# Taking the magic number off batch 0 on TensorE, and reordering units 0 and 7, in a gated attention and mixture-of-experts block

**Trace summary.** One profiled execution on the slowest core, in us unless ns is written; L12 is line 12 of the kernel. 1 busy time (PEld: TensorE's weight loads), 2 busy tenths in 40 slices (PEclk: granted clock), 3 DMA queues, 4 the chain that ended last, 5 costly groups with the idle time before them and its releaser, 6 DMA issues.

```text
span 174.1 us, 2351 instructions
## 1 busy us (share of the span) xinstructions
PE 154.7 (89%) x708; PEld 123.0 (71%) x709; DVE 123.0 (71%) x258; ACT 105.0 (60%) x225; POOL 81.0 (47%) x102
## 2 busy tenths in 40 slices
PE   0033979999999999999999999999999999999991
PEld 0022447777888788778888888878888888888880
DVE  0999883897779989998788776943476655544553
ACT  2588843578669699765755534884664444454530
POOL 4350653245773565535445444363565554444410
PEclk9999999999999999999999999999999999999998
DMA  4599910000399998223321125303899100000003
GB/s 130 134 403 400 402 72 0 2 4 4 122 244 223 315 400 327 62 90 89 92 92 43 64 81 204 101 0 94 250 249 332 73 4 0 0 0 2 0 0 121
DMA packets 11488, 22.74 MB, mean 131 GB/s; under 512 B 1986, under 2 KB 3010, under 8 KB 11476
## 3 DMA queue, kind: packets, MB, share of 16 engines
q1 hardware_dynamic: 10900, 22.07, 39.6%
q10 hardware_dynamic: 576, 0.52, 1.0%
HBM read 21.51 MB, written 1.09 MB: 130 GB/s over the span
## 4 chain that ended last, share of the span: by engine, by line
PE 79%; DVE 8%; ACT 4%; POOL 2%; issue 2%; DMA 2%; DVEq 1%; POOLq 0%
PE bank L1127 49%; PE bank L1232 4%; PE bank L1236 4%; PE bank L1234 4%; PE bank L1233 4%; PE bank L1239 4%; PE bank L1240 4%; DMA x<-xs 2%; ACT xc L440 1%; ACT cw L432 1%; POOL rstd L337 1%; PE bank L1101 1%; DVE amax_x L758 1%; PE bank L1249 1%; POOL x L343 1%
## 5 line engine op out<-in xcount | busy, mean ns | idle before, releaser
L349 POOL TENSOR_TENSOR w_lo<-w_raw,w_hi 128x512 fp32r<-128x512 f32 (+1 forms) x34 | 42.8, 1259 | 58.8 <-ACT w_hi L510 52.8
L1127 PE MATMUL bank<-h_hi,w_hi 128*128 128x512 f32 x130 | 51.6, 397 | 0.4 <-DVE silu L865 0.3
L1127 PE MATMUL bank<-h_hi,w_lo 128*128 128x512 f32 x130 | 50.7, 390 | 0.0
L1127 PE MATMUL bank<-h_lo,w_hi 128*128 128x512 f32 x130 | 50.7, 390 | 0.0
L531 ACT ACTIVATE a_hi<-bank 128x512 fp32r<-128x512 f32 (+1 forms) x34 | 20.3, 598 | 31.1 <-DVE bank L878 30.5
L355 POOL TENSOR_TENSOR w_lo<-w_raw,w_hi 128x256 fp32r<-128x256 f32 x33 | 24.7, 748 | 14.1 <-ACT w_hi L514 14.0
L878 DVE TENSOR_TENSOR bank<-silu,bank 128x512 f32<-128x512 f32 x32 | 22.3, 696 | 11.4 <-PE bank L1127 9.3
L887 DVE TENSOR_TENSOR a_lo<-bank,a_hi 128x512 fp32r<-128x512 f32 x32 | 22.0, 689 | 10.6 <-ACT a_hi L531 10.3
L1127 PEld LDWEIGHTS bank<-h_hi,w_hi 128*128 128x128 f32 x130 | 24.4, 188 | 6.1 <-issue 1.0
L1127 PEld LDWEIGHTS bank<-h_hi,w_lo 128*128 128x128 f32 x130 | 24.4, 188 | 5.2
L1127 PEld LDWEIGHTS bank<-h_lo,w_hi 128*128 128x128 f32 x130 | 24.4, 188 | 4.8
(11 more groups left out here) (161 smaller groups left out, 211.3 us busy)
## 6 DMA issues: line engine op xcount, KB each, us to landing
w_raw<-w_full SPq DMA_DIRECT2D x32, 384.0 KB, 8.0
mix_b<-rows_dram SPq DMA_DIRECT2D x8, 256.0 KB, 6.8
out_t<-fin SPq DMA_DIRECT2D x4, 256.0 KB, 2.1
mix_b<-rows_dram SPq DMA_DIRECT2D x4, 224.0 KB, 6.6
mix_b<-rows_dram SPq DMA_DIRECT2D x4, 192.0 KB, 6.2
mix_b<-rows_dram SPq DMA_DIRECT2D x4, 160.0 KB, 6.0
x<-xs SPq DMA_DIRECT2D x2, 256.0 KB, 6.7
cw<-ctx_t SPq DMA_DIRECT2D x2, 256.0 KB, 7.1
```

Of the source, the lines that this page charges most:

```text
L349: nc.gpsimd.tensor_tensor(w_lo[:, n % 2, 0:cols], w_raw[:, n % RING, 0:cols], w_hi[:, n % 2, 0:cols].bitcast(F32), ALU.subtract).then_inc( ...
L1127: last = nc.tensor.matmul(out, w[k][a], x_of[k][b], start=(start and k == 0 and i == 0), stop=(stop and k == blocks - 1 and i == 2))
```

**Old kernel.**

| | before |
|---|---|
| median of 3 runs | 176.09 us (176.09 to 176.16) |
| the profiled execution: its time, its span | 175.86 us, 174.1 us |
| TensorE products, busy | 154.7 us (89%), 708 |
| VectorE, busy | 123.0 us (71%), 258 |
| ScalarE, busy | 105.0 us (60%), 225 |
| GpSimd, busy | 81.0 us (47%), 102 |
| GpSimd, low part of 128x512 weights, mean | 1259 ns, 34 times |
| GpSimd, low part of 128x256 weights, mean | 748 ns, 33 times |
| the chain that ended last, share by engine | TensorE 79%, VectorE 8%, ScalarE 4%, GpSimd 2% |
| granted TensorE clock, mean | 0.997 |

**Task.**

```python
# x: 4 x 256 x 256 (1024 tokens of 256), fp32
y = layernorm(x)
xq = quantise y to float8_e4m3 by blocks of 1 x 128, and scale back
wq = quantise ctx (4 x 256 x 256) to float8_e4m3 by blocks of 128 x 128, and scale back
x = x + tanh(g_xattn) * einsum('emk,enk->emn', xq, wq)
h = layernorm(x)
top 4 of 8 experts by softmax(h @ gate_w.T), their weights made to sum to 1
moe = sum over the chosen e of weight_e * ((silu(h @ wg_e.T) * (h @ wu_e.T)) @ wd_e.T)   # 176 rows each
shared = sigmoid(h @ shared_gate_w.T) * ((silu(h @ swg.T) * (h @ swu.T)) @ swd.T)        # 704 rows
out = x + tanh(g_ffn) * (moe + shared)
```

**Change tried.** The rounded x of batch 0 is no longer made by VectorE: it adds the magic number only, and TensorE forms the transposed difference as two fp32 products into the same PSUM tile, the sum times the identity and `xe` (magic number less a constant) times minus the identity. ScalarE's copy takes off the constant by its bias. The copy stands behind the magic number of batch 1's context. The low part of unit 0's weights is made in two halves, gate first, up after the second layer norm; one keep-clock product less is issued ahead of the first products. At unit 7, VectorE's `acts(7)` goes ahead of `exponents_ctx(2)`, and ScalarE's `high_a(7)` ahead of `magic_ctx(2, 2)`.

```diff
@@ gpsimd
-            nc.gpsimd.tensor_copy(eye_b[:], eye[:]).then_inc(consts, 1)
+            nc.gpsimd.tensor_copy(eye_b[:], eye[:])
+            nc.gpsimd.tensor_scalar(minus_eye[:], eye[:], -1.0, None, ALU.mult).then_inc(consts, 1)
...
+            def low_first(which):
+
+                cols = slice(which * KC * P, (which + 1) * KC * P)
+                pool.wait_ge(gu_hi_done, 1)
+                nc.gpsimd.tensor_tensor(w_lo[:, 0, cols], w_raw[:, 0, cols], w_hi[:, 0, cols].bitcast(F32), ALU.subtract)\
+                    .then_inc(gate_lo_done if which == 0 else gu_lo_done, 1)
...
             pool.wait_ge(cq_ready[1], 1)
-            low_gu(0)
+            low_first(0)
             residual_sum_0()
             low_gate_w()
             inverse_std1(0)
             inverse_std1(1)
             pool.wait_ge(y2_ready, 2)
+            low_first(1)
             weights(0)
@@ scalar
             def copy_xqt(b):
                 a.wait_ge(xqt_psum, b + 1)
-                nc.scalar.activation(xqt[:, b], qt_view(b), ACT.Copy).then_inc(xqt_ready, 1)
+                if b == 0:
+                    nc.scalar.activation(xqt[:, b], QT[b][:].rearrange("p (k t) -> p k t", k=KC), ACT.Identity, bias=least[:])\
+                        .then_inc(xqt_ready, 1)
+                else:
+                    nc.scalar.activation(xqt[:, b], qt_view(b), ACT.Copy).then_inc(xqt_ready, 1)
...
             magic_x(1, 2)
+            magic_ctx(1, 1)
             copy_xqt(0)
-            magic_ctx(1, 1)
             high_gu(0)
...
             middle(7)
+            high_a(7)
             magic_ctx(2, 2)
-            high_a(7)
             front(8)
@@ vector
+            def sum_with_magic_x(b, magics):
+
+                flat = "p j k c -> p (j k c)"
+                v.wait_ge(magic_done, magics)
+                nc.vector.scalar_tensor_tensor(xc[:, tile_slice(b)].rearrange(flat), xe[:, tile_slice(b)].rearrange(flat), LEAST,
+                                               xc[:, tile_slice(b)].rearrange(flat), ALU.add, ALU.add).then_inc(xq_ready, 1)
...
             scales_x(1, max_1)
-            round_by_magic_x(0, 1)
+            sum_with_magic_x(0, 1)
...
             low_a(6)
+            acts(7)
             exponents_ctx(2)
-            acts(7)
             exponents_x(2)
@@ tensor
+            def transpose_less_magic(b):
+
+                pe.wait_ge(xq_ready, b + 1)
+                pe.wait_ge(consts, 1)
+                for jj, j in enumerate(tiles(b)):
+                    for k in range(KC):
+                        out = QT[b][:, k * S + jj * P:k * S + (jj + 1) * P]
+                        nc.tensor.matmul(out, xc[:, j, k, :], eye[:], start=True, stop=False)
+                        last = nc.tensor.matmul(out, xe[:, j, k, :], minus_eye[:], start=False, stop=True)
+                last.then_inc(xqt_psum, 1)
...
                 pe.wait_ge(gate_split, 1)
-                pe.wait_ge(gu_lo_done, 1)
+                pe.wait_ge(gate_lo_done, 1)
...
-            transpose_xq(0)
+            transpose_less_magic(0)
             attend(0)
...
             transpose_y2_by_blocks(1)
-            keep_clock_up(2)
+            keep_clock_up(1)
 
             first_products()
             w = w_gu(0, 1)
+            pe.wait_ge(gu_lo_done, 1)
             three_passes(UP[0][:], w[:1], tokens(0)[:1], True, False)
```

More of the change, by code:

```diff
@@ L122, in flamingo_gated_block @@
         eye_b = sb("eye_b", [P, P], BF16)
+        minus_eye = sb("minus_eye", [P, P])
         bank = [stack.enter_context(nc.psum_tensor(f"bank{i}", [P, HN], F32)) for i in range(8)]
@@ L177, in flamingo_gated_block @@
         h_hi_done, h_lo_done = sem("h_hi_done"), sem("h_lo_done")
+        gate_lo_done = sem("gate_lo_done")
         gu_hi_done, gu_lo_done = sem("gu_hi_done"), sem("gu_lo_done")
```

**Outcome.** About level: a run takes 0.37% less time than it did.

| | before | after |
|---|---|---|
| median of 5 runs | 176.09 us (176.06 to 176.16) | 175.37 us (175.32 to 176.0) |
| ratio | | 0.9963, interval 0.9948 to 0.9978 |
| the profiled execution: its time, its span | 175.86 us, 174.1 us | 176.0 us, 174.2 us |
| TensorE products, busy | 154.7 us, 708 | 157.4 us, 720 |
| VectorE, busy | 123.0 us, 258 | 122.0 us, 257 |

The kernel is faster by 0.72 us. The execution that the profiler took is not a usual one: of the five, four took 175.32 to 175.52 us (spans 173.4 to 173.6) and this one 176.0 us (174.2). So it shows the less common kind; a trace of a usual one is shown under the experiments.

The account below looks back on a forecast made before the run. TensorE was taken to bound the kernel from the first gate product, a ScalarE, VectorE and GpSimd chain before it, VectorE in unit 7. Terms -0.48, -0.1 and +0.1 to 0.5, likeliest near -0.4, gave 175.7 us, range 175.3 to 176.2.

Parts of the forecast that it names:

- three terms: Whole kernel: -0.48 us at unit 7, -0.1 from one keep-clock product less, +0.1 to 0.5 at the start.
- the keep-clock product: Ahead of the first products: one keep-clock product less returns 0.1 us, the rest being hidden by ScalarE's high parts.
- the halved low part: Start, GpSimd: low part of unit 0's weights ahead of the residual sum falls from 1.27 to about 0.74 us.
- the late copy: Start: copy behind batch 1's magic number ends near 16.7, attention starts 1.1 us later, costing up to 0.5 us.
- the forecast's own condition: Start: if attention products run faster after fp32 products (six in ten), sum within 0.1 us; if not, 0.4 to 0.5 later.
- Unit 7, the main cause: Unit 7: VectorE's mask ahead of the mixing delays TensorE; mixing first returns 0.48 us, nothing later stalls up to 90 us.
- The saved pass of VectorE: Start, batch 0: VectorE saves one pass but then waits for ScalarE's scaling of batch 1, so the saving is lost.
- The fp32 products in the time left: Start: the eight fp32 products fit in the time left on TensorE ahead of batch 0's attention.
- the forecast's slower case: Start: fp32 products lasting beyond 16.1 us delay copy, attention and sum another 0.5 us or more: 176.5 us, chance 0.11.

**Why the prediction was right, and which of its steps missed.**

The forecast was 175.7 us, faster, from three terms; 175.37 us was measured, 0.72 us under before where 0.4 was forecast. The direction and the largest term were right. Of the smaller terms the keep-clock product and the halved low part brought nothing, the loss by the late copy was larger than said, and a third of the gain came from where no term looked. The 175.7 us lay between two groups that the forecast's own condition implies, one for each rate of TensorE; the executions fell near 175.4 and near 176.0 us, and the median is that of the more common group. That 175.37 us lies so near the low end of the range, 175.3, is due to the time outside the span: by the 0.5 us inside the span alone it would have been about 175.6.

- **Unit 7, the main cause: right.** The step: VectorE's mask of exponents, 1.52 us long, stood ahead of the mixing that TensorE's next gate product waits for; with the mixing first, 0.48 us come back and nothing later takes them. The order of unit 7 alone, put into the kernel before, took 175.62 us against 176.13, and in its trace the gate product began at 58.77 instead of 59.26 us. The whole change, timed beside it, took 175.5 us, with a median span of 173.6 us against its 173.5: inside the span unit 7 is the entire gain. With the whole rework of the start but unit 7 as before, the kernel took 176.28 us against 176.19: no gain. The mask took 1.52 us beside GpSimd's low part of a 128x512 weight tile and 0.42 us where GpSimd left it alone. At 0.42 us the mixing could have begun at 57.4 instead of 58.44 us and TensorE would have lost nothing (an estimate from these rows). So the stall most likely had two parts, the order and the long mask; no run moved the low part away to show it.
- **The saved pass of VectorE: right.** It was said to be lost, since VectorE waits for ScalarE's scaling of batch 1 next. Its mask for that batch began at 13.34 us before and at 13.32 after.
- **The fp32 products in the time left: right.** They ran from 11.72 to 15.5 us, and the copy that reads them began at 16.07; the forecast's slower case had them last beyond 16.1 us.
- **The late copy and TensorE's rate: right in kind, the loss too small.** The step: the copy of the transposed x, 1.1 us later, leaves the residual sum where it was if TensorE has risen to its full rate behind the fp32 products (six in ten), and costs 0.4 to 0.5 us if not. Ten of fifteen executions of the kernel after were of the first kind, with the sum at 19.43 us (19.39 before) and the first product at 26.55 us (26.52 before). Five were of the second, where the sum came at 20.07 us: a loss of 0.68 us. The copy began 1.08 us later and, from fp32, took 0.1 us longer (0.67 against 0.57); at the slow rate ScalarE's residual then began 0.84 us later than before (18.79 against 17.95 us), and the sum had only about 0.17 us to spare there, as the low part had held it before. At the fast rate the four attention products were 0.43 us and the four transposes behind them 0.2 us shorter, and the residual began at 18.16 us. With the rounding back on VectorE, so without the fp32 products, all ten executions had spans of 174.1 or 174.2 us. With the copy put back ahead of the magic number, the sum came at 19.58 us though the rate was low. So the fp32 products don't speed up the start; they make up, in most executions, for what the late copy costs.
- **The halved low part: no gain.** GpSimd finished it and then stood 0.57 us (1.20 in the slow kind), waiting for ScalarE's residual.
- **The keep-clock product: missed.** It was to return 0.1 us. From the start of the last transposes to the first product it was 1.01 us before (25.51 to 26.52) and 1.00 after (25.55 to 26.55). In both traces the first product begins 0.14 or 0.15 us behind the end of the first half of the high part that ScalarE makes of the transposed tokens (26.37 and 26.41 us), so it most likely waited for that already before; the profile names no releaser there, and no run shows it.
- **What no term held.** Device time less span fell from 2.1 to 1.8 us. All fifty executions of the kernels with twelve or more TensorE products added lay between 1.75 and 1.95 us, fp32 or bf16 alike; of the 68 without, 55 lay at 2.04 to 2.28 us and 13 below 2.0. So 176.09 to 175.37 us is about 0.5 us inside the span (174.0 or 174.1 to 173.6) and about 0.25 outside. That it goes with the added products is shown: sixteen bf16 or eight fp32 products, read by nobody and added to the kernel with the order of unit 7 alone, brought 1.9 us where that kernel without them had 2.1. By which mechanism is open, since the trace covers only the span, and so is whether instructions of another engine would do the same.

TensorE's rate shows in how long its products take: the four attention products took 0.61 us in one trace and 1.04 us in the other trace of the same kernel, after the same idle time of 1.3 us. Their 1024 columns are 0.43 us at 2.4 GHz and 0.85 us at 1.2 GHz, the same 0.43 us apart. The granted clock that the profile lists reads 1.00 for both stretches and does not show the slow one. The Trainium skill, "TensorE: Matmul & The Clock Gate", section "What's actually happening", has it that the array's clock is gated to half by default, that activity opens the gate, and that the point of the rise varies from run to run. By that rule one program can come in two groups of times, and the traces agree in the products' durations: same program, same times up to the copy within 0.02 us, 0.43 us apart on four products.

The eight fp32 products that stand in for batch 0's transposes leave sixteen records, which follow each other by 0.213 us, twice 128 columns at 1.2 GHz. That the rate was the slow one there shows in the run with fourteen 128-column bf16 products put right behind them, which follow each other by 0.107 us. The Trainium skill, "FP8 and Floating Point Precision", section "TensorE Precision Notes", counts four passes for a true fp32 product; the trace agrees, with two records of two passes each per product.

**What to carry to other kernels.**

Where the limiting engine waits on a queue of another, look first at what stands ahead of the releasing instruction: moving one entry on VectorE and one on ScalarE at unit 7 was worth 0.5 us, and all the rework of the start nothing inside the span. Ask also why the instruction ahead takes so long: the same mask took 0.42 us elsewhere. A step that is moved from an engine with a forced wait behind it saves nothing, and a transfer of work that makes a stage start later pays only if its rate there is sure; take several executions before reading a single trace as the usual one. Compare device times and spans side by side, since a gain can lie outside the span.

**What was not expected of the hardware.**

- The time outside the span: 2.1 us in 55 of 68 executions with 708 or 709 TensorE products on the profile's page, 1.75 to 1.95 us in all 50 with 720 to 734. Open.
- VectorE's mask over 128x512 took 1.52 us beside GpSimd's low part of 128x512 weights (56.99 to 58.51 against 56.95 to 58.24 us) and 0.41 to 0.43 us where GpSimd stood idle or had small work; moved behind the mixing it took 0.92 us beside a shorter low part. In the four cases looked at where it overlapped a low part (at 56.99, 65.18 and 69.43 us before, at 58.69 us with the order of unit 7 alone) it ended 0.27 to 0.29 us after GpSimd's instruction did. So the order of unit 7 also spared VectorE 0.6 us on this instruction; its whole busy time fell from 123.0 to 122.6 us.
- The same program shows TensorE at either rate at 16.8 us, 1.3 us after 3.8 us of fp32 products. With eight such products ending 1.7 us before the attention, and TensorE idle for the same 1.3 us, the one trace taken was still slow there.
